# A loop over image pairs against the same program written out, in a GroupNorm and linear-attention kernel

### Which function is being tuned?

```python
xn = gn(x)                                   # 32 groups of 16 channels, eps 1e-5
q = einsum('bcn,dc->bdn', xn, Wq) + bq
k = einsum('bcn,dc->bdn', xn, Wk) + bk
v = einsum('bcn,oc->bon', xn, Wv) + bv
vk = einsum('bcn,bdn->bcd', v, k)            # no softmax: 512 x 64 per image
out = x + (gamma * einsum('bcd,bdn->bcn', vk, q) + xn)
```

### Which lines change?

The helper that runs the periods on each engine no longer makes a loop. It calls the same period function seventeen times with integers. The diff is whole:

```diff
         def periods(eng, period):
 
-            period(0, 0)
-            with eng.Fori(0, IMAGES // 2 - 1) as it:
-                period(it * 2 + 1, 1)
-                period(it * 2 + 2, 0)
-            period(IMAGES - 1, 1)
-            period(IMAGES, 0)
+            for p in range(IMAGES + 1):
+                period(p, p % 2)
```

### Where does the old version spend its time?

The page is one execution under the profiler, slowest core; times in us unless marked ns, Lnnn a source line. Parts: engine busy times, 40 slices in busy tenths (PEclk is TensorE's granted clock), DMA queues, the critical chain, the costliest instruction groups (busy, mean ns, idle before and its releaser), DMA issues.

```text
span 1412.2 us, 23575 instructions
## 1 busy us (share of the span) xinstructions
PE 1347.0 (95%) x6148; PEld 889.5 (63%) x6148; DVE 1037.8 (73%) x1831; ACT 661.7 (47%) x1217; POOL 772.0 (55%) x978
## 2 busy tenths in 40 slices
PE   0999999999999999999999999999999999999997
PEld 0666666566665666656666666666666666666663
DVE  6485968679595795958779496884968769596656
ACT  0564544545454454544545345454454445445450
POOL 2474655646456464646646466564656636566460
PEclk9999999999999999999999999999999999999998
DMA  7423909358191663909457192762909449092326
GB/s 282 163 76 121 357 16 343 122 176 301 66 354 59 242 235 117 358 12 319 151 191 286 41 352 86 258 220 96 358 27 315 161 149 328 35 353 90 150 90 238
DMA packets 140543, 271.76 MB, mean 192 GB/s; under 512 B 8560, under 2 KB 8560, under 8 KB 140400
## 3 DMA queue, kind: packets, MB, share of 16 engines
q1 hardware_dynamic: 140400, 270.04, 53.6%
HBM read 135.79 MB, written 134.22 MB: 191 GB/s over the span
## 4 chain that ended last, share of the span: by engine, by line
PE 82%; DVE 10%; issue 4%; ACT 1%; SPq 1%; DMA 1%; DVEq 0%; POOL 0%; ACTq 0%; POOLq 0%
PE ps_qk L577 28%; PE ps_xT L589 13%; PE ps_S L620 8%; PE ps_ring L678 8%; PE ps_ring L674 8%; PE ps_S L621 7%; DVE bn L778 4%; PE ps_ring L647 4%; PE ps_kT L605 3%; DVE xT_lo L837 2%; ACT xT_hi L494 1%; DVE mv L791 1%; PE ps_ring L632 1%; PE ps_ring L703 1%; SPq L300 1%
## 5 line engine op out<-in xcount | busy, mean ns | idle before, releaser
L403 POOL TENSOR_TENSOR xT_lo<-xT_whole,xT_hi 128x512 fp32r<-128x512 f32 x240 | 307.9, 1283 | 516.0 <-ACT xT_whole L501 513.5
L494 ACT ACTIVATE xT_hi<-ps_xT 128x512 fp32r<-128x512 f32 x512 | 305.9, 597 | 513.6 <-PE ps_S L621 465.3
L577 PE MATMUL ps_qk<-X,W_fold 128*128 128x512 f32 x1024 | 529.7, 604 | 1.2 <-POOL W_fold L367 1.2
L589 PEld LDWEIGHTS ps_xT<-identity,X 128*128 128x128 f32 x2048 | 255.8, 142 | 247.8 <-issue 237.0
L385 POOL TENSOR_SCALAR X<-X,scale_a,beta 128x512 f32<-128x512 f32 x512 | 390.9, 775 | 9.3 <-POOL scale_a L372 9.0
L880 DVE TENSOR_TENSOR X<-ps_ring,X 128x512 f32<-128x512 f32 x496 | 328.6, 684 | 67.7 <-PE ps_ring L678 64.0
L778 DVE BATCH_NORM_STATS2 bn<-X 128x6 f32<-128x512 f32 x512 | 323.6, 680 | 4.1 <-DMA X<-in_x_dram 3.4
L589 PE MATMUL ps_xT<-identity,X 128*128 128x128 f32 x2048 | 311.0, 275 | 0.0
L837 DVE TENSOR_TENSOR xT_lo<-ps_xT,xT_hi 128x512 fp32r<-128x512 f32 x272 | 185.6, 682 | 158.8 <-ACT xT_hi L494 157.6
L620 PE MATMUL ps_S<-xT_hi,kT_hl 128*128 128x512 f32 x512 | 235.3, 460 | 18.3 <-issue 16.5
L577 PEld LDWEIGHTS ps_qk<-X,W_fold 128*128 128x128 f32 x1024 | 189.6, 192 | 56.0 <-issue 17.7
(11 more groups left out here) (81 smaller groups left out, 898.3 us busy)
## 6 DMA issues: line engine op xcount, KB each, us to landing
X<-in_x_dram SPq DMA_DIRECT2D x256, 512.0 KB, 5.8
out_dram<-X SPq DMA_DIRECT2D x256, 512.0 KB, 4.5
X<-in_L_conv_Wv_dram SPq DMA_DIRECT2D x1, 1024.0 KB, 12.8
xT_whole<-in_L_conv_bv_dram SPq DMA_DIRECT2D x1, 256.0 KB, 6.3
X<-in_L_conv_Wq_dram SPq DMA_DIRECT2D x1, 128.0 KB, 2.5
X<-in_L_conv_Wk_dram SPq DMA_DIRECT2D x1, 128.0 KB, 2.7
b_raw<-in_L_conv_bq_dram SPq DMA_DIRECT2D x1, 0.2 KB, 6.0
b_raw<-in_L_conv_bk_dram SPq DMA_DIRECT2D x1, 0.2 KB, 5.9
```

Source lines behind the costliest of these rows:

```text
L403: nc.gpsimd.tensor_tensor(xT_lo[:, j, :], xT_whole[:, :], xT_hi[:, j, :].bitcast(f32), ALU.subtract).then_inc(s_xTlo[BY_POOL], 1)
L494: nc.scalar.activation(xT_hi[:, s % CHUNKS, :], ps_xT[s % 2][:, :], ACT.Copy).then_inc(s_xThi, 1)
L577: mm = nc.tensor.matmul(ps_qk[t % 2][:, :], W_fold[parity][:, c, :], X[parity][:, c, t * TN:(t + 1) * TN], start=(c == 0), stop=(c == CC - 1))
L589: last = nc.tensor.transpose(ps_xT[s % 2][:, c * P:(c + 1) * P], X[parity][:, c, s * P:(s + 1) * P], identity[:, :])
```

### How fast was the old version?

| | |
|---|---|
| time, median of three runs | 1414.44 us (1414.82, 1414.44, 1410.18) |
| span of the profiled execution | 1412.2 us |
| TensorE matmuls (PE) busy | 1347.0 us, 95% |
| TensorE weight loads (PEld) busy | 889.5 us, 63% |
| VectorE (DVE) busy | 1037.8 us, 73% |
| GpSimd (POOL) busy | 772.0 us, 55% |
| ScalarE (ACT) busy | 661.7 us, 47% |
| packets of the data queue, share of 16 DMA engines | 53.6% |

### Did it help?

The edit saved 1.7% of the run time.

| | before | after |
|---|---|---|
| time, median | 1414.35 us (1410.18 to 1414.82) | 1389.25 us (1387.71 to 1389.90) |
| ratio | | 0.9832, 95% interval 0.9813 to 0.9851 |
| span of the profiled execution | 1412.2 us | 1388.2 us |
| matmuls (PE) busy | 1347.0 us | 1336.5 us |
| span less that (PE idle) | 65.2 us | 51.7 us |

The written-out program is 25.1 us (1.7%) faster, over four runs of each; the kernel before had one run more than in its own table, of 1414.25 us. The profiled spans differ by 24.0 us, and the last two rows split that: TensorE stands still for 13.5 us less, and works 10.5 us less on the same 6148 matmuls.

What follows compares the result with a forecast made beforehand. The prediction took TensorE to bound the kernel, its matmuls busy 84.63 of 85 us in the loop. It summed 1414.4 - 16.5 (gaps) - 10.2 (slow clock) = 1387.7 us and forecast 1388 us, range 1381 to 1397 us.

Steps and rivals of the forecast that it cites:

- Six gaps, 16.5 us: Before the first matmul of the sum, at six jumps back: TensorE waits of 2.7 us on average, worth 16.5 us.
- what could make it fall short: At the period's boundary: part of each gap might be filled by another engine's lateness; no size given.
- The gap is the refilling of the instruction stream after the jump: At the loop's six jumps back: the 2.7 us gaps were taken for refilling of the instruction stream.
- a second price of 1.7 us at half clock: After each of six gaps: TensorE's clock falls to about 0.50, losing 1.7 us of full-speed work, 10.2 us in all.
- Register arithmetic: Inside the loop: its removal has nearly no room to gain on TensorE, whose matmuls are busy 84.63 of 85 us.
- Other engines' jumps: In the loop on engines besides TensorE: the prediction said only that other engines' slack doesn't count; no size given.
- The strongest way to a slower kernel: At sixteen period boundaries: fetch stalls of 2.7 + 1.7 us, costing 70 us, giving 1458 us; slower by over 0.3%: 0.05.
- The sum: Whole kernel: 1414.4 us less 16.5 us for the gaps and 10.2 us for the clock gives 1387.7 us.

### Why was the prediction right?

The main cause is shown. At each of the loop's six jumps back TensorE stood still for 2.7 us while code was fetched again, 16.5 us in all, and five of these six standstills had a fall of its clock to half behind them, which cost a further 1.7 us each. With TensorE alone written out the kernel took 1389.99 us; with the loop kept and a prefetch hint for its jump, which left nothing to fetch at the jumps, it took 1387.53 us, beside 1412.44 us for the kernel before on that chip.

- **Six gaps, 16.5 us, would go.** They went whole. The idle time of TensorE fell by 13.5 us, not 16.5, since 1.0 us of short waits at the boundaries, hidden in the gaps until then, came into view and the waits for the next image's statistics grew by 1.7 us. The prediction had named the first of these as what could make it fall short. About 0.3 us is spread over the rest.
- **The gap is the refilling of the instruction stream after the jump.** This was an inference from the place of the gaps, and it is borne out. In the trace of the kernel before, TensorE's six jumps back took 3.4 to 3.7 us each, and one packet of instructions began within 0.1 us of the start of each gap. With the prefetch hint, one added instruction in each trip, the loop's body stayed at hand: no instruction packet moved from 240 to 1260 us, the six jumps took 0.22 to 0.26 us, and the first gap went from 2.67 to 0.26 us. The written-out program brought 50 packets for TensorE, and none of them lies at a gap of its matmuls of over 0.25 us. By TensorE's own records the jump is 216 to 257 ns where it is taken and nothing is fetched, and 80 to 83 ns for the last one, which isn't taken. Only about 0.1 us of such a jump shows as idle time of the matmuls.
- **Each gap has a second price of 1.7 us at half clock, 10.2 us in all.** The mechanism was right: an ordinary wait of 2.6 us, put into the program without a loop, had the same fall behind it. "Each" was not. In the profiled execution of before, five of the six gaps had a fall behind them, 8.5 us. One further fall of the same size stood near its end, long after the last jump, and the profiled execution after had none there. These are windows of 3 us of the kernel before (the columns are the length, then busy us of TensorE's matmuls, its weight loads, VectorE, ScalarE and GpSimd, then TensorE's clock, DMA share and GB/s):

```profile
1379.00:1382.00 3.00, 2.86 (x4) 1.29 (x5) 0.09 (x1) 0.00 (x0) 0.00 (x0) 0.58 0.00 0
1382.00:1385.00 3.00, 2.54 (x5) 0.71 (x3) 0.35 (x1) 0.00 (x0) 0.00 (x0) 0.85 0.00 0
```

The clock of 0.58 and 0.85 loses 1.7 us (0.42 x 3 and 0.15 x 3). The fall lies on eight matmuls of one step, which are here in the kernel before, in the changed kernel, and in the one with TensorE alone written out (start, us, work):

```profile
1379.14 5.40 PE L647 MATMUL ps_ring<-WvT,ST 128*128 128x512 f32 x8 [0.98 <-DVE ST L852]
1356.16 3.70 PE L643 MATMUL ps_ring<-WvT,ST 128*128 128x512 f32 x8 [0.98 <-DVE ST L848]
1354.45 5.40 PE L651 MATMUL ps_ring<-WvT,ST 128*128 128x512 f32 x8 [0.98 <-DVE ST L856]
```

The third has no loop on TensorE and the fall all the same, so this fall isn't owed to the loop. With it, 8.5 + 1.7 is nearly all of the 10.5 us by which the busy time shrank: the term of 10.2 us came out by luck as well as by reason, and what the gaps' falls were worth in these executions is 8.5 us.
- **Register arithmetic counts for nothing.** It holds: the loop with the hint keeps all of it and is as fast as the straight program (1387.53 us, beside 1389.25 us).
- **Other engines' jumps don't count.** It holds: with those four left in the loop the whole gain was there, and with those four written out and TensorE's loop kept 2.2 us was gained. In the profiled executions that is one fall of the clock less, the one near the end; what parts the medians isn't shown.
- **The strongest way to a slower kernel, that the long program outruns its fetch.** It didn't happen. In thirteen stretches of 85 us, from 125 to 1230 us, the matmuls are busy for 84.53 or 84.54 us in each, and the program moved 1.21 MB of instructions where the loop moved 1.72 MB.

The sum said 26.7 us. The profiled spans differ by 24.0 us: the idle time fell by 3.0 us less than the term for it, by the waits that came into view and grew (1.0 + 1.7 us) and 0.3 us more, and the busy time by 0.3 us more than its own. The medians of the timed runs differ by 25.1 us.

### What carries over to other kernels?

Where the profile shows an engine that is otherwise busy standing still for "issue" once per trip, ahead of the first instruction of the loop, look for the fetch of the jump's target: the record of the jump itself (here 3352 to 3688 ns) and the instruction packets in the trace (here 9 a trip on TensorE's queue) show it. Write out that engine's program, or hint the jump: here 1389.99 and 1387.53 us, beside 1412.44 us. Writing out that one engine was enough here; the hint was tried on all five at once. A standstill like these, 2.6 to 3.1 us on a busy TensorE, is to be priced with the clock's fall behind it, here 1.7 us on top of 2.7 at five of six, and the falls are to be counted in the rows rather than taken as one for each gap. The arithmetic on wait values was worth nothing here, where TensorE's matmuls are busy for 84.5 of 85 us in the middle of the written-out program.

### What did the runs show of the hardware that was not expected?

- A standstill of 2.6 to 3.1 us was followed by half the clock (0.50) five times out of six in three executions. Which one was spared differed: the third in the kernel before and in the one with standstills put in, the second where TensorE alone kept the loop. What decides it was not tried. In the kernel before, each fall began within 1.3 us of the first matmul after the gap.
- With the prefetch hint the instruction queues moved 0.33 MB, against 1.72 MB for the same loop without it and 1.21 MB for the straight program. None of it moved between 240 and 1260 us: a body of 1766 TensorE instructions stayed at hand over six jumps, where the same loop without the hint brought 9 packets on TensorE's queue in each trip.
- In all three kernels with TensorE's program written out the 15 later waits on the statistics are 0.29 us each ((31.3 - 26.9) / 15 for the change itself), and in the three with the loop 0.20 to 0.21 us ((29.6 - 26.6) / 15 for before). So the written-out form goes with 0.1 us more per period at this place. This was only seen, not explained.
